# A Mamba stage in float32: silu by ScalarE's Silu, softplus sums on GpSimd, decay exponentials three state pairs ahead

**Profiler page.** The page is one execution under the profiler, slowest core; times in us unless marked ns, Lnnn a source line. Parts: engine busy times, 40 slices in busy tenths (PEclk is TensorE's granted clock), DMA queues, the critical chain, the costliest instruction groups (busy, mean ns, idle before and its releaser), DMA issues.

```text
span 2822.2 us, 38034 instructions
## 1 busy us (share of the span) xinstructions
PE 2314.9 (82%) x13484; PEld 1228.7 (44%) x13484; DVE 2021.1 (72%) x2267; ACT 1333.0 (47%) x2874; POOL 1539.5 (55%) x996
## 2 busy tenths in 40 slices
PE   8888888898677777877877777788787788888888
PEld 5665554555333333333333333333332366555456
DVE  4455447557299998999989999899999644545573
ACT  4445443433354554545454545455554354545334
POOL 3233323113387888878787878877887333334130
PEclk9999999999799998999899999989998799999999
DMA  3000010010000000000000000000000000000000
GB/s 109 0 0 0 0 69 0 0 70 0 10 1 1 1 3 4 12 1 1 1 6 12 1 1 1 6 3 1 1 1 1 0 1 0 0 0 1 1 0 15
DMA packets 9357, 23.54 MB, mean 8 GB/s; under 512 B 1360, under 2 KB 5808, under 8 KB 8208
## 3 DMA queue, kind: packets, MB, share of 16 engines
q1 hardware_dynamic: 9232, 21.87, 2.1%
HBM read 20.82 MB, written 1.05 MB: 8 GB/s over the span
## 4 chain that ended last, share of the span: by engine, by line
DVE 30%; issue 28%; PE 24%; POOL 12%; ACT 6%; POOLq 0%; DVEq 0%; DMA 0%; SPq 0%; ACTq 0%
DVE ps L1161 11%; DVE arena L1166 10%; POOL arena L530 7%; PE ps L610 3%; PE ps L949 3%; PE ps L584 3%; POOL arena L1209 3%; DVE arena L1136 2%; PE ps L901 2%; POOL arena L1234 2%; PE ps L593 2%; PE ps L572 1%; ACT arena L1092 1%; PE ps L601 1%; PE ps L735 1%
## 5 line engine op out<-in xcount | busy, mean ns | idle before, releaser
L1234 POOL TENSOR_TENSOR arena<-arena 128x640 f32<-128x640 f32 x512 | 800.1, 1572 | 262.6 <-DVE arena L1166 262.4
L1166 DVE TENSOR_TENSOR_SCAN arena<-arena,ps 128x640 f32<-128x640 f32 x512 | 761.2, 1487 | 17.7
L949 PE MATMUL ps<-arena,rep 32*128 32x320 f32 x2048 | 450.8, 515 | 285.1 <-DVE arena L1166 168.2
L1092 ACT ACTIVATE arena<-ps 128x638 f32<-128x638 f32 x512 | 357.4, 698 | 456.0 <-PE ps L941 454.3
L240 ACT ACTIVATE arena<-ps 128x512 f32<-128x512 f32 (+3 forms) x488 | 267.9, 561 | 529.6 <-PE ps L593 152.9
L530 POOL TENSOR_TENSOR arena<-arena 128x1024 f32<-128x1024 f32 x128 | 242.2, 1893 | 479.8 <-DVE arena L478 479.8
L1161 DVE TENSOR_TENSOR ps<-ps,arena 128x640 f32<-128x640 f32 x512 | 417.7, 816 | 85.9 <-PE ps L949 85.6
L941 PE MATMUL ps<-arena,rate 32*128 32x320 f32 x2048 | 451.5, 519 | 2.2 <-DVE arena L1136 2.2
L949 PEld LDWEIGHTS ps<-arena,rep 32*128 32x128 f32 x2048 | 172.3, 197 | 554.3 <-DVE arena L1166 329.8
L243 DVE COPY arena<-ps 128x512 f32<-128x512 f32 (+1 forms) x344 | 242.5, 710 | 213.6 <-PE ps L291 85.0
L416 ACT ACTIVATE arena<-ps,arena 128x256 f32<-128x256 f32 x512 | 235.1, 477 | 73.8 <-DVE arena L472 73.8
(11 more groups left out here) (144 smaller groups left out, 3465.0 us busy)
## 6 DMA issues: line engine op xcount, KB each, us to landing
bq<-in_bq SPq DMA_DIRECT2D x5, 1024.0 KB, 5.8
bo<-in_bo SPq DMA_DIRECT2D x3, 1024.0 KB, 7.8
m<-in_mtaps SPq DMA_DIRECT2D x4, 512.0 KB, 4.5
resid<-in_x SPq DMA_DIRECT2D x4, 256.0 KB, 4.1
wk<-in_wk SPq DMA_DIRECT2D x2, 512.0 KB, 4.6
wv<-in_wv SPq DMA_DIRECT2D x2, 512.0 KB, 7.5
wo<-in_wo SPq DMA_DIRECT2D x2, 512.0 KB, 8.5
wf<-in_wf SPq DMA_DIRECT2D x2, 512.0 KB, 9.0
```

Source lines behind the costliest of these rows:

```text
L949: mm = nc.tensor.matmul(ps_u(n, k), rep[rows, q * 8:q * 8 + 8, :].rearrange("p e n -> p (e n)"), B["u"][rows, p, i, :], start=True, stop=True)
L1092: nc.scalar.activation(B["da"][:, n % DEEP, :, 1:SEQ], ps_dt_pair[:, :, 1:SEQ], ACT.Exp).then_inc(s["da"], 1)
L1166: nc.vector.tensor_tensor_scan(whole(B["h"], n % HDEEP), whole(B["da"], n % DEEP), ps_dbu(n), 0.0, ALU.mult, ALU.add).then_inc(s["h"], 1)
L1234: nc.gpsimd.tensor_tensor(B["h"][:, n % HDEEP], B["h"][:, n % HDEEP], B["csb"][:, p:p + 1, :].to_broadcast([P, 2, SEQ]), ALU.mult).then_in ...
```

**Timings so far.**

| | before |
|---|---|
| median of 3 runs | 2817.74 us |
| profiled execution, its own time | 2823.96 us |
| its span in the profile | 2822.2 us |
| busy TensorE matmul / VectorE / GpSimd / ScalarE | 82% / 72% / 55% / 47% |
| mean granted TensorE clock | 0.937 of full speed |

**Reference program.**

```python
def mamba_block(x, ip_w, cw, cb, xp_w, dtp_w, dtp_b, A_log, Dp, op_w):
    xz = jnp.einsum('bsd,ed->bse', x, ip_w)
    xi, z = jnp.split(xz, 2, axis=-1)
    conv = causal_depthwise_conv(xi, cw) + cb          # 4 taps
    xi = jax.nn.silu(conv)
    dt, Bm, Cm = jnp.split(jnp.einsum('bse,fe->bsf', xi, xp_w), [8, 24], axis=-1)
    dt = jax.nn.softplus(jnp.einsum('bsr,er->bse', dt, dtp_w) + dtp_b)
    dA = jnp.exp(dt[..., None] * -jnp.exp(A_log))
    dBu = dt[..., None] * Bm[:, :, None, :] * xi[..., None]
    # over time: h = dA * h + dBu ; y = sum over states of h * C
    y = (ys + xi * Dp) * jax.nn.silu(z)
    return jnp.einsum('bse,de->bsd', y, op_w)
# for each layer: h = h + mamba_block(rmsnorm(h), ...)
```

**Modification.** Both silus become one ScalarE activation each, read from PSUM, in place of a chain of copy, exponential, clamp on GpSimd, logarithm, exponential and product on GpSimd. Every silu is followed by an explicit load of the table that has exponential and logarithm. Two of the three softplus combinations go from VectorE to GpSimd, and ScalarE has one more pass (`v`). The decay exponentials have six buffers in place of four and run three steps ahead of u in place of one. The z projection moves from front steps 6 and 7 to step 11, the C projection to step 14, and the residual sum stands after the scan of step 13.

```diff
+RATES, RATE_LEAD = 6, 3
-            two("da", DEEP)
+            two("da", RATES)
 # mamba_tensor, front
-                if n in (3, 4):
+                if n in (2, 4):
...
-                if n in (6, 7):
...
+                if n == 11:
+                    pe.wait_ge(s["w_z"], l * 16 + 16)
+                    for i in range(2):
+                        if i == 0:
+                            pe.wait_ge(s["bev"], g + 1)
+                        else:
+                            pe.wait_ge(s["z"], g * 2 + 1)
+                        nc.tensor.matmul(ps_front, w_z[:, i * P:(i + 1) * P], B["hn"][:, CONV - 1:], start=True, stop=True).then_inc(s["z_full"], 1)
+            LATE = (11,)
+            def burst_u(n, g, p):
+                if n == 0:
+                    pe.wait_ge(s["u"], g + 1)
+                pe.wait_ge(s["h"], g * STATES + n + 3)
+                spread_u(n, p)
+            def burst_dt(n, g, l, p, after):
+                m = n + RATE_LEAD
+                if m < STATES or after is not None:
+                    pe.wait_ge(s["da"], g * STATES + m + 1)
...
 # mamba_tensor, states
-                        burst(n, g, l, p, after)
+                        if n not in LATE:
+                            pe.wait_ge(s["da"], g * STATES + min(n + RATE_LEAD + 1, STATES if after is None else n + RATE_LEAD + 1))
+                        burst_u(n, g, p)
+                        if n not in LATE:
+                            burst_dt(n, g, l, p, after)
...
+                    if g is not None and n in LATE:
+                        burst_dt(n, g, l, p, after)
 # mamba_scalar, front
+                if n in (2, 4):
+                    i = (n - 2) // 2
+                    act.wait_ge(s["conv"], g * 2 + (i + 1))
+                    nc.scalar.activation(B["xi"][:, p, i, :], ps_front, ACT.Silu, bias=layer_vector(l, V_CONVB + i)).then_inc(s["xi"], 1)
+                    act.preload_act_table_set("natural_log_exp_and_others")
...
+                if n == 9:
+                    act.wait_ge(s["e"], g + 1)
+                    nc.scalar.activation(whole(B["w"]), whole(B["e"]), ACT.Identity, bias=1.0).then_inc(s["w"], 1)
+                    nc.scalar.activation(whole(B["q"]), whole(B["e"]), ACT.Square, scale=0.5 ** 0.5).then_inc(s["q"], 1)
+                    act.wait_ge(s["w"], g + 1)
+                    nc.scalar.activation(whole(B["l"]), whole(B["w"]), ACT.Ln).then_inc(s["l"], 1)
+                    nc.scalar.activation(whole(B["w"]), whole(B["w"]), ACT.Identity, bias=-1.0).then_inc(s["v"], 1)
...
+                if n == 11:
+                    if g >= 2:
+                        act.wait_ge(s["yg"], g * 2 - 1)
+                    for i in range(2):
+                        act.wait_ge(s["z_full"], g * 2 + (i + 1))
+                        nc.scalar.activation(B["zs"][:, p, i, :], ps_front, ACT.Silu).then_inc(s["z"], 1)
+                    act.preload_act_table_set("natural_log_exp_and_others")
...
+            def decay(k):
+                act.wait_ge(s["dtfull"], k + 1)
+                if k >= RATES:
+                    act.wait_ge(s["h"], k + (DEEP + 1 - RATES))
+                nc.scalar.activation(B["da"][:, k % RATES, :, 1:SEQ], ps_dt_pair[:, :, 1:SEQ], ACT.Exp).then_inc(s["da"], 1)
 # mamba_scalar, states
+                        decay(g * STATES + n + RATE_LEAD)
 # mamba_vector, front
                 if n == 11:
-                    dve.wait_ge(s["l"], g + 1)
-                    nc.vector.scalar_tensor_tensor(c, c, -1.0, a, ALU.add, ALU.subtract).then_inc(s["s1"], 1)
-                if n == 12:
                     dve.wait_ge(s["q"], g + 1)
                     dve.wait_ge(s["s1"], g + 1)
+                    nc.vector.scalar_tensor_tensor(whole(B["w"]), whole(B["w"]), 0.0, whole(B["q"]), ALU.max, ALU.min).then_inc(s["s2"], 1)
-                if n == 13:
...
-                    nc.vector.tensor_tensor(whole(B["dt"], p), whole(B["r"]), c, ALU.subtract).then_inc(s["dt"], 1)
 # mamba_pool, front
...
-                if n == 4:
...
-                if n == 8:
...
+                if n == 9:
...
+                    nc.gpsimd.tensor_tensor(whole(B["r"]), whole(B["r"]), whole(B["e"]), ALU.add).then_inc(s["er"], 1)
+                if n == 10:
+                    pool.wait_ge(s["l"], g + 1)
+                    pool.wait_ge(s["v"], g + 1)
+                    nc.gpsimd.tensor_tensor(whole(B["w"]), whole(B["w"]), whole(B["l"]), ALU.subtract).then_inc(s["s1"], 1)
+                if n == 12:
...
+                    nc.gpsimd.tensor_tensor(whole(B["dt"], p), whole(B["r"]), whole(B["w"]), ALU.subtract).then_inc(s["dt"], 1)
```

More of the change, by code:

```diff
@@ L30 @@
 BANK = 512
-ARENA = 19203 + 1280
+ARENA = 20803
 QUADS = HEADS // 4
@@ L139, in program @@
         mb = phase("mamba", "pre_full pre_e pre_l pre_s pre_t pre_done raw w_z w_x w_o fold built rate diag nega0 nega "
-                            "sq ms lnv rs hn conv cv xe xc xl xs xi z_full z ze zc zl zg zs xd_full x96 bfull bev cfull cev "
-                            "wbc zdt_full abs relu er e w l q s1 s2 dt u dtfull ufull da dbu h hc yfull yg o_full resid")
+                            "sq ms lnv rs hn conv xi z_full z xd_full x96 bfull bev cfull cev "
+                            "wbc zdt_full abs relu e w l v q er s1 s2 dt u dtfull ufull da dbu h hc yfull yg o_full resid")
         fin = phase("fin", "sq ms lnv rs xn")
@@ L786, in two @@
                 B[name] = a.take(sets * 2 * SEQ).rearrange("p (s i t) -> p s i t", s=sets, i=2)
-            for n in ("ex", "ez", "cv", "c", "a", "r"):
+            for n in ("e", "w", "l", "q", "r"):
                 two(n)
@@ L860, in turn @@
                 after, layer_after = (None, None) if one is None else one[:2]
-                states(0, SPLIT, after, layer_after, 1 - parity, (g, l, b), after, two)
+                states(0, SPLIT, after, layer_after, 1 - parity, (g, l, b), two, two)
             def layer(l, last):
@@ L874, in mamba_loop @@
                 front(n, 1, 0, 1, 1)
-            states(0, SPLIT, 0, 0, 0, None, 0, (1, 0, 1, 1))
+            states(0, SPLIT, 0, 0, 0, None, (1, 0, 1, 1), (1, 0, 1, 1))
             for l in range(LAYERS):
@@ L892, in front @@
                     nc.tensor.matmul(ps_front, mean_w[:], B["sq"], start=True, stop=True).then_inc(s["ms"], 1)
-                if n in (3, 4):
-                    i = n - 3
+                if n in (2, 4):
+                    i = (n - 2) // 2
                     if i == 0:
@@ L898, in front @@
                     else:
-                        pe.wait_ge(s["cv"], g * 2 + 1)
+                        pe.wait_ge(s["xi"], g * 2 + 1)
                     for k in range(CONV):
@@ L902, in front @@
                     mm.then_inc(s["conv"], 1)
-                if n in (6, 7):
[L904 to L910, removed]
-                if n == 8:
+                if n == 6:
                     pe.wait_ge(s["w_x"], l * 16 + 16)
-                    pe.wait_ge(s["z"], g * 2 + 2)
-                    pe.wait_ge(s["xi"], g + 1)
+                    pe.wait_ge(s["xi"], g * 2 + 2)
                     for i in range(2):
@@ L917, in front @@
                     mm.then_inc(s["xd_full"], 1)
-                if n in (9, 10):
-                    i = n - 9
+                if n in (7, 8):
+                    i = n - 7
                     if i == 0:
@@ L924, in front @@
                     nc.tensor.matmul(ps_front, w_x[:, W_DT + i * P:W_DT + (i + 1) * P], B["x96"], start=True, stop=True).then_inc(s["zdt_full"], 1)
-                if n in (11, 12):
-                    k = n - 11
+                if n in (9, 14):
+                    k = (n - 9) // 5
                     if k == 0:
@@ L930, in front @@
                     else:
-                        pe.wait_ge(s["bev"], g + 1)
+                        pe.wait_ge(s["z"], g * 2 + 2)
                     for i in range(2):
@@ L954, in start @@
                 pe.wait_ge(s["dt"], 1)
-                spread_dt(0, 0, 0, 0)
-            def burst(n, g, l, p, ahead):
-                k = g * STATES + n
+                for n in range(RATE_LEAD):
+                    if n > 0:
+                        pe.wait_ge(s["da"], n + 1)
+                    spread_dt(n, 0, 0, 0)
+            def burst_u(n, g, p):
                 if n == 0:
                     pe.wait_ge(s["u"], g + 1)
[L961 to L966, removed]
-                        pe.wait_ge(s["dt"], g + 2)
[L968 to L972, removed]
+                pe.wait_ge(s["h"], g * STATES + n + 3)
[4 more added lines that the diff above has]
+                    pe.wait_ge(s["da"], g * STATES + m + 1)
+                    if m == STATES:
+                        pe.wait_ge(s["rate"], after[1] + 1)
+                        pe.wait_ge(s["dt"], g + 2)
+                    if m < STATES:
+                        spread_dt(m, g, l, p)
+                    else:
+                        spread_dt(m - STATES, after[0], after[1], 1 - p)
```

(87 more changed lines are left out.)

5 lines of the change are left out of this document (removed).

**Estimate beforehand.** VectorE was taken to set the pace in the state-space stage. Saving 4.4 us less 2.2 us of new waits leaves 2.2 us a sequence, 70 us over 32 sequence-layers: 2748 us, range 2690 to 2812.

**Outcome.** The edit cost 6.1% of the run time.

The changed kernel takes 2993.32 us (median of 4 runs, 2988.9 to 2994.05) beside 2819.34 us for the kernel before (median of 4 runs): a ratio of 1.0614, 95% interval 1.0595 to 1.0633. It is 174 us slower, 5.4 us for each of the 32 sequences.

What follows compares the result with a forecast made beforehand.

Steps and rivals of the forecast that it cites:

- a lead of three states of 2.3 us hides most of it: Conv silus: two loads, 2.6 us, delay the next decay exponential; running it three states ahead mostly hides TensorE's wait.
- gain 4.4 us a sequence: State-space stage, VectorE: two softplus instructions leave, 3.6 us a sequence, and the logarithm's wait of 0.8 us goes.
- the loads' exposed cost and the wait for GpSimd: New waits, 2.2 us a sequence: conv silu loads not fully hidden, and VectorE's minimum waiting for GpSimd's subtraction.
- the loads of the convolutions' silus: ScalarE: each conv silu puts two loads, 2.6 us, between a convolution and the next decay exponential.
- ten passes or so: ScalarE loses about ten passes and gains six table loads a sequence, 7.7 us, on an engine half idle.
- the wait of 0.8 us: VectorE's wait for the softplus logarithm, 0.8 us a sequence, expected to go with the two instructions moved off.
- The rival: Four of six loads, 5.1 us, and 0.8 us GpSimd wait show on VectorE: 1.5 us longer, 2866 us; slower overall 0.15.

**Why the prediction was wrong.**

The forecast was 2748 us with 0.80 for faster; the kernel came out at 2993 us, 174 us slower than before.

**The main cause is the table loads.** Silu in ScalarE's own table, between exponentials of another table, brings six loads of 1.283 us a sequence. With the silus replaced by a function that needs no load, and all else as changed, the kernel took 2860.93 us in place of 2993.32 us: 132 of the 174 us. With the softplus already back on VectorE the same replacement gained 93 us (2944.57 to 2851.55 us), so the price depends on what stands beside it. Six such loads put into the kernel before, with nothing else changed, took it from 2823.11 to 3108.44 us; there the first load of each pair waits for its convolution or projection to end, so this shows that loads cost, and not how much they cost in the changed kernel.

**The step that failed: "a lead of three states of 2.3 us hides most of it".** The forecast let VectorE gain 4.4 us a sequence and put the loads' exposed cost and the wait for GpSimd together at 2.2 us. The lead is not slack. There is one pair of PSUM banks for the spread of dt: the spread for state n+3 needs the exponential of n+2 to have read the banks, and TensorE waits for that same exponential before it spreads u for state n, although VectorE already has the decay it needs next. So TensorE and ScalarE still hand over once a step, as before, and a late ScalarE stops u at once. In the trace one u spread after each of the two convolutions waits 1.88 us for a reload and an exponential, and 0.85 us when the loads are left out. VectorE's wait for u rose from 28.3 us in 11 sequences to 91.2 us in 9.75, from 2.6 to 9.4 us each. Taking away the wait ahead of u alone gained 44 us; the same wait then stood ahead of dt, in the same queue.

**What the forecast did not price: the z silu and the fourth softplus pass.** It spoke of the loads of the convolutions' silus. The two z projections share one PSUM bank, so the second waits for the first z silu and, with it, for that silu's load: 1.86 us, and 0.58 us without the load. And not all of the lost lead is due to loads: ScalarE's softplus passes, with one pass more than before, stop u at step 9 for 1.87 us a sequence, with the loads or without them, and for 1.24 us when that pass is taken out. The forecast also let ScalarE lose ten passes or so; by the code it loses six of 0.74 us and gains one, and with the loads its busy time rose from 22.9 to 27.5 us a sequence.

**What was not in the sum: TensorE's clock.** With the two pauses of 1.9 us before and between the z projections the granted clock falls to half for some 13 us in a sequence; over the window it was 0.83, before 0.92. Matmuls in those two pauses and in two more of 1.9 us at the convolutions raised it to 0.93 and gained 62 us with every load still there. Part of the loads' price is paid in this coin, so the two numbers are not to be added.

**Also not in the sum: the moved projections.** The forecast priced the softplus and the silus, and left out that the C projection went behind the skip and reduce of step 12 and the output projection behind all of them. Taken alone, putting both back gains 8 us; with the loads out and the softplus back on VectorE it gains 86 us, from 2851.55 to 2765.38 us. In the kernel before, the output projection ran while TensorE would have waited for the gate (VectorE's product with silu(z)); with the loads out, the softplus back and the projections as changed, TensorE stood 2.54 us for the gate and then ran 5 us of matmuls at the half clock before the next u. Which of the two moves costs was not separated.

**Right in kind, wrong in size: the softplus.** Two combinations did leave VectorE, 3.6 us a sequence, and the wait of 0.8 us with them. But the minimum left behind got slower, 0.80 to 2.06 us, and waits 1.3 us for GpSimd: 2.6 of the 4.4 us came back there, and VectorE's busy time in the window, 454.0 us for 11 sequences and 390.1 us for 9.75, fell only from 41.3 to 40.0 us each. With everything else as changed, the two combinations back on VectorE and ScalarE's extra pass gone, the kernel was 49 us faster. The Trainium skill, "GPSIMD Engine Reference", section 1. Specifications, says that GpSimd shares its SBUF interfaces with VectorE and that VectorE's instructions with two SBUF inputs contend for them. The trace agrees: the minimum has two such inputs, and of it and GpSimd's product the one that started second took longer. Before, the minimum started 0.16 us ahead and took 0.80 us, the product 2.03 us; after, it started 0.17 us behind and took 2.06 us, the product 1.55 us.

**The rival came nearest.** It let four loads and 0.8 us of waiting show, 1.5 us a sequence on balance, and gave 2866 us; measured were 5.4 us. Its mechanism, loads that reach VectorE, held; its price was too low, as it knew nothing of the clock or of the projections.

With loads and softplus undone and the projections back in their places, 2765 us remain, 2% under the kernel before. That is the shorter silu chain, with no clamps and products on GpSimd, the later z projection, and the lead; which of them earns it was not separated. That kernel computes another function, and a true silu would need another way than this one.

**What to carry to other kernels.**

Buffers for three steps ahead are a lead only if no single-buffered stage and no wait in the same queue ties the steps together: follow the hand-over (who overwrites what, and which wait stands ahead of it) before counting steps as slack. Price an activation function of another table as a load each way in the queue it stands in, not as a share of the engine's idle time. When work moves off the engine that sets the pace, look at what then runs beside what stays, and which of the two starts first, and at what filled each wait before.

**What the runs showed of the hardware.**

- A table load took 1283 ns in every row, and where the next activation had nothing else to wait for it started 0.01 to 0.02 us behind it (load from 1329.14 for 1.28 us, exponential at 1330.43). The Trainium skill, "ScalarE: Activation LUTs", section What ACT_TABLE_LOAD costs, states 1283 ns and a drain of about 1380 ns, 2.66 us for a switch; the first agrees, the drain does not show in this trace.
- TensorE's clock (full speed 2.4 GHz, half 1.2 GHz) fell to half within the second of two pauses of 1.87 and 1.86 us with 1.6 us of matmuls between them, and was back at full speed some 13 us after that pause. Without the loads, where pauses of 1.87 and 0.58 us stand in the same places, it did not fall there.
- Six loads added to the kernel before, each pair behind the convolution or projection that it waits for, cost 8.9 us a sequence, more than the 7.7 us that they last on ScalarE; the granted clock fell from 0.92 to 0.82 with them.
- A VectorE instruction with two SBUF inputs and a GpSimd product, 128x640 in float32, did not run at full pace side by side, and whichever started first kept its time: the VectorE instruction took 0.80 us when it was ahead, the product then 2.03 us; the product took 1.55 us when it was ahead, the VectorE instruction then 2.06 us.
